# Attention products of a sandwich block: from float32 matmuls to three bf16 products on bf16 pairs

## The chip, the cores and the metric

One Trainium2 chip, all 8 cores, each running the same program on its own 2 of the 16 sequences (2 x 2048 rows of 1024). The metric is device time in microseconds of the slowest core. An engine is named as in the profile: PE is the matmul engine, PEld its weight loads, DVE, ACT and POOL the three elementwise engines, SP the queue that starts DMAs.

## The reference

```python
x = x + layernorm(attn(layernorm(x), wq, wk, wv, wo))
x = x + layernorm(ffn(layernorm(x), theta, phi, theta_noise, phi_noise))

# attn: 16 heads of 64, windows of 256 rows; a window's queries see the window
# before it and their own, masked to the last 256 keys
scores = einsum('bhjqd,bhjkd->bhjqk', q, k2) / sqrt(64)
attn = softmax(where(mask, scores, -inf));  out = einsum('bhjqk,bhjkd->bhjqd', attn, v2)
return out.reshape(B, S, D) @ wo.T

# ffn
real = x @ cos(theta + theta_noise);  imag = x @ sin(phi + phi_noise)
return sqrt(real * real + imag * imag)
```

All inputs and outputs are float32.

## The kernel before

**Layout of the work.** Each core walks 16 blocks of 256 rows (g = 0..15; g = 0 and 8 begin a sequence and have no window before them). Within a block there are 8 steps (s = 0..7), one for each pair of heads. After the last block comes the ffn, block by block. Every large product (K, Q, V and the output projection, and the ffn) is made of three bf16 products (high x high, high x low, low x high) of operands split into a bf16 value and a bf16 remainder (`three`). The split is made when a result leaves PSUM: ACT copies out the bf16 value, then DVE subtracts it from the PSUM value (`scalar_tensor_tensor`) and writes the remainder. Scores and P V are the exception: K, Q (scaled by 0.125), V, the probabilities P and their transposes are float32, and these two products are float32 matmuls.

**One step.** A hand-written order fixes, for every engine, the sequence of its instructions; each engine works through its own sequence in that order, and semaphores join them. A step issues: `transposes` of the P of query half 0; a piece of dense work (`go`); `scores` of the next head pair, query half 0 (`nxt(0)`); dense work; `transposes` of query half 1; dense work; `scores` of half 1 (`nxt(1)`); dense work; `attend`, which is P V of the head pair; dense work. In steps 0 and 1 the dense work is V's second half and the output projection of the block before; in steps 2 to 6 it is K and Q of the next block in half-products of 12 matmuls of 256 columns; in step 7 it is V's first half. Together with a `go`, one entry of `later` is issued: layer norm pieces, and in blocks 1 to 15 the sin and cos of the ffn weights, split as well.

**Scores** (L464). For two heads at a time, each on 64 of the 128 rows of the array, 128 queries against 384 keys, into two of the three PSUM banks of `SB`. In odd blocks the 384 keys lie in one piece, in even blocks in two (256 and 128); in g = 0 and 8 there are only 128 or 256. After it DVE adds the mask on the edges (L479) and takes the maximum (L481) for each head, ACT takes the exponential (L484), DVE the reciprocal of the sum (L489), POOL scales P (L493).

**Transposes** (L505). Three 128 x 128 transposes by PE in float32 for each head into one of two banks `TB`; ACT copies head 0 out to `pt_sb` (L511), DVE head 1 (L514).

**P V** (L541). Two heads, each on 64 of the 128 columns of the array; V is the stationary operand. Four matmuls for each head (256, 256, 128, 128 columns), two of them in g = 0 and 8. It waits for all four copies of the transposes.

**Copies out of PSUM of K, Q and V.** K and Q by ACT (L343), from the two banks `DB` that all dense work of this phase takes in turn; V by DVE (L377), from both banks at once. A bank's next product waits until the copy is done (`bfree`).

Of the kernel before, what the change touches and what calls it, by code (L numbers as in the profile page):

```python
# [7 lines left out]
F32 = mybir.dt.float32  # L8
BF16 = mybir.dt.bfloat16
# [67 lines left out]
def build_nc(seqs=2, nblk=8):  # L77
# [17 lines left out]
    with contextlib.ExitStack() as ctx:  # L95
# [238 lines left out]
        def kq_out(g, m, which, b, t):  # L334
            ac.wait(t, tok.get(("s", g - 1, m)))
            if which == 0:
                o = m * 512 + (g % 2) * 256
                dst = k_sb[:, o:o + 256]
                sc = 1.0
            else:  # L340
                dst = q_sb[:, m * 256:(m + 1) * 256]
                sc = 0.125
            te = ac.inc(lambda e: e.activation(dst, bank[b][:, 0:256], AF.Copy, scale=sc))  # L343
            bfree[b] = (te,)
            tok["kq", which, g, m] = te

        def v_steps(g, nh):
# [3 lines left out]
            def step(k2):  # L351
# [19 lines left out]
                if k2 == 3:  # L371
                    for tt in range(2):
                        b = st["b"][tt]
                        dst = v_sb[:, (g % 2) * 2048 + tt * 1024 + nh * 512:
                                   (g % 2) * 2048 + tt * 1024 + (nh + 1) * 512]
# [3 lines left out]
                        tok["v", g, nh] = te  # L379

# [60 lines left out]
        def scores(g, hp, qs):  # L441
# [16 lines left out]
            t = None  # L458
            for n, (a, b, buf, tk) in enumerate(pieces):
                for e2 in range(2):  # L460
                    lq = q_sb[64 * e2:64 * e2 + 64, hp * 256 + qs * 128:hp * 256 + qs * 128 + 128]
                    o = hp * 512 + buf * 256 + tk
                    rk = k_sb[64 * e2:64 * e2 + 64, o:o + b - a]
# [32 lines left out]
        def transposes(g, hp, qs):  # L496
            ps = tiles(g, qs)
            c0 = ps[0] * 128
            for e2 in range(2):
                u = unit(e2, qs)  # L500
                b = TB[e2]
                pe.wait(tok["p", e2, qs], *bfree[b])
                t = None
                for p in ps:
                    t = pe.inc(lambda e, p=p, u=u, b=b: e.transpose(  # L505
                        bank[b][:, p * 128:(p + 1) * 128], p_sb[:, u + p * 128:u + (p + 1) * 128], eye[:]))
                tok["t", qs] = t
                dst, src = pt_sb[:, u + c0:u + 384], bank[b][:, c0:384]
# [7 lines left out]
                tok["pt", e2, qs] = te  # L516

        def attend(g, hp):
            j0 = g % nblk == 0
            b, h0 = AB, (hp % 2) * 256  # L520
            pe.wait(*(tok["pt", e2, qs] for e2 in range(2) for qs in range(2)))
            pe.wait(tok["v", g, hp // 4], *bfree[b])
            pv, cv = ((g - 1) % 2) * 2048, (g % 2) * 2048
            t = None
# [5 lines left out]
            for n, (vo, a, z, (q0, q1)) in enumerate(plan):  # L530
                for e2 in range(2):
                    lv = v_sb[:, vo + (2 * hp + e2) * DH:vo + (2 * hp + e2 + 1) * DH]
                    base = e2 * 768
                    if q1 - q0 == 256:
                        rp = pt_sb[:, base + a:base + z].rearrange("p (a b) -> p a b", b=256)[:, :, 0:128]
                        out = bank[b][64 * e2:64 * e2 + 64, h0:h0 + 256].rearrange("p (a b) -> p a b", b=128)
                    else:
                        rp = pt_sb[:, base + a:base + z]
                        out = bank[b][64 * e2:64 * e2 + 64, h0 + q0:h0 + q1]
                    t = pe.inc(lambda e, lv=lv, rp=rp, out=out, s=(n == 0), z2=(n == len(plan) - 1):  # L540
                               e.matmul(out, lv, rp, start=s, stop=z2))  # L541
            tok["av", g, hp] = t
# [280 lines left out]

        pbf, ptbf, wbf = p_sb[:].bitcast(BF16), pt_sb[:].bitcast(BF16), wreg[3][:]
        qrt = [((pbf[:, 0:1536], pbf[:, 1536:3072]), (aoh[:], aol[:])),
               ((ptbf[:, 0:1536], ptbf[:, 1536:3072]), (xth[:], xtl[:]))]
        sums = [(wbf[:, 0:8192], wbf[:, 8192:16384]), (k_sb[:].bitcast(BF16), v_sb[:].bitcast(BF16))]
        hold = [v[:, i * 512:(i + 1) * 512] for v, n in ((q_sb, 4), (x_sb, 2)) for i in range(n)]
        T1, T3, T2, T4 = range(4)
# [333 lines left out]
        for g in range(NB):  # L1163
            last = g == NB - 1
            for s in range(HP):
# [209 lines left out]
```

How the kernel before makes its waits and increments, by code:

```python
    def emit(self, eng):  # L67
        for fn, sem, n in self.ops:
            if fn is None:
                eng.wait_ge(sem, n)
            elif sem is None:
                fn(eng)
            else:
                fn(eng).then_inc(sem, n)
```

## Time and profile before

| | us |
|---|---|
| median of 3 runs | 2561.04 (2560.53 to 2561.51) |
| span of the profiled execution, slowest core | 2559.3 |
| spans of the 8 cores | 2553.0 to 2559.3 |
| PE busy in the span | 2506.2 (98%) |
| DVE busy | 1400.9 (55%) |
| ACT busy | 967.5 (38%) |
| POOL busy | 542.6 (21%) |

Of the profiled execution, the page gives the span from the first to the last instruction; what lies around it is not recorded, and the median of the runs is 1.7 us over it. Busy time of PE is not time at its peak: matmuls overlap, and their ends are modelled, so distances between starts say more than durations. A float32 matmul stands in the trace as two instructions, one after the other.

### The profile page before, as it was taken

To read this page: it belongs to the slowest core of one execution; us is meant where nothing else is said; L and a number is where in the kernel's file an instruction comes from. 1 tells how busy PE (TensorE), PEld (TensorE's weight loads), DVE (VectorE), ACT (ScalarE), POOL (GpSimd) and SP (SyncE) were. 2 spreads that over 40 slices of the span, in tenths; PEclk is the share of its full clock that TensorE was granted. 3 is DMA by queue.
4 is the path that set the end of the run, shared out by engine and by line. 5 is a ranking of instruction groups with operands and counts; after the bars stand their busy time and mean duration, and the time that the engine had idled before them with its cause. 6 is when DMAs were issued, how large, how long until landed. Compare 5 with 4: busy or idle time off the path is not lost.

```text
span 2559.3 us, 46990 instructions; the slowest of 8 cores (2553.0 to 2559.3 us)
## 1 busy us (share of the span) xinstructions
PE 2506.2 (98%) x16605; PEld 1533.4 (60%) x16764; DVE 1400.9 (55%) x2804; ACT 967.5 (38%) x2196; POOL 542.6 (21%) x677
## 2 busy tenths in 40 slices
PE   7999999999999999999999999999999999999998
PEld 6656575758575756656675757575744444444443
DVE  6545454546454546455454545464555467667675
ACT  4424242424242425334342424242535233344333
POOL 0212132222122222212121322221222101111111
PEclk9999999999999999999999999999999999999999
DMA  8111121211111122221221211111263645654563
GB/s 266 61 39 62 38 67 34 67 42 59 42 59 43 58 59 75 67 49 60 58 67 34 67 35 66 42 59 42 72 211 93 184 127 147 157 117 133 142 157 79
DMA packets 261671, 213.51 MB, mean 83 GB/s; under 512 B 178240, under 2 KB 227648, under 8 KB 260416
## 3 DMA queue, kind: packets, MB, share of 16 engines
q1 hardware_dynamic: 261440, 210.49, 29.5%
q8 instruction: 138, 2.26, 0.4%
q14 instruction: 93, 0.76, 0.1%
HBM read 117.64 MB, written 50.33 MB: 66 GB/s over the span
## 4 chain that ended last, share of the span: by engine, by line
PE 94%; issue 2%; DVE 2%; ACT 1%; DMA 0%; POOLq 0%; SPq 0%; DVEq 0%; POOL 0%; ACTq 0%
PE pb L324 23%; PE pb L963 20%; PE pb L399 13%; PE pb L365 13%; PE pb L464 8%; PE pb L541 7%; PE pb L505 6%; PE pb L757 3%; PE pb L621 2%; ACT L484 1%; ACT p_sb L484 0%; DVE pt_sb L514 0%; DVE stats L481 0%; DMA mask_s<-mask 0%; DVE pb L479 0%
## 5 line engine op out<-in xcount | busy, mean ns | idle before, releaser
L324 PE MATMUL pb<-xth,wreg 128*128 128x256 bf16 x3840 | 693.2, 273 | 0.3 <-ACT k_sb L343 0.3
L493 POOL TENSOR_SCALAR p_sb<-p_sb,stats 128x384 f32<-128x384 f32 (+2 forms) x512 | 364.3, 723 | 1254.6 <-DVE stats L489 576.1
L484 ACT ACTIVATE p_sb<-pb,stats 128x384 f32<-128x384 f32 (+2 forms) x512 | 286.3, 560 | 752.8 <-DVE stats L481 728.3
L324 PE MATMUL pb<-xtl,wreg 128*128 128x256 bf16 x1920 | 523.3, 273 | 0.0
L324 PEld LDWEIGHTS pb<-xth,wreg 128*128 128x128 bf16 x3840 | 375.2, 98 | 109.3 <-issue 65.2
L479 DVE TENSOR_TENSOR pb<-pb,mask_s 128x256 f32<-128x256 f32 (+1 forms) x512 | 210.1, 410 | 300.3 <-PE pb L464 300.2
L399 PE MATMUL pb<-wreg,aoh 128*128 128x512 bf16 x995 | 302.1, 379 | 3.6 <-issue 2.4
L365 PE MATMUL pb<-wreg,xth 128*128 128x512 bf16 x979 | 295.1, 379 | 9.0 <-issue 4.8
L481 DVE TENSOR_REDUCE stats<-pb 128x1 f32<-128x384 f32 (+2 forms) x512 | 272.8, 533 | 53.9 <-DVE pb L479 1.4
L514 DVE COPY pt_sb<-pb 128x384 f32<-128x384 f32 (+2 forms) x256 | 135.3, 529 | 213.4 <-PE pb L505 212.8
L464 PE MATMUL pb<-k_sb,q_sb 64*128 64x384 f32 (+2 forms) x1408 | 225.1, 419 | 1.2 <-ACT p_sb L484 0.6
L505 PE MATMUL pb<-eye_s,p_sb 128*128 128x128 f32 x1440 | 200.2, 273 | 1.1 <-DVE xtl L252 1.1
L324 PEld LDWEIGHTS pb<-xtl,wreg 128*128 128x128 bf16 x1920 | 188.0, 98 | 19.2
L188 POOL TENSOR_TENSOR stats<-stats,cst_s 128x1 f32<-128x1 f32 (+1 forms) x96 | 57.5, 599 | 667.1 <-DVE stats L185 657.3
L365 PE MATMUL pb<-wreg,xtl 128*128 128x512 bf16 x509 | 192.9, 379 | 0.6
L541 PE MATMUL pb<-pt_sb,v_sb 128*64 128x128 f32 (+1 forms) x1920 | 185.6, 334 | 7.6 <-DVE pt_sb L514 7.5
L399 PE MATMUL pb<-wreg,aol 128*128 128x512 bf16 x488 | 185.3, 380 | 0.9 <-issue 0.3
L505 PEld LDWEIGHTS pb<-eye_s,p_sb 128*128 128x128 f32 x1440 | 167.3, 141 | 22.9 <-issue 4.1
L489 DVE RECIPROCAL stats<-stats 128x2 f32<-128x2 f32 x256 | 42.5, 166 | 251.7 <-ACT p_sb L484 251.7
L541 PEld LDWEIGHTS pb<-pt_sb,v_sb 128*64 128x64 f32 x1920 | 121.8, 137 | 79.9 <-issue 47.3
L365 PEld LDWEIGHTS pb<-wreg,xth 128*128 128x128 bf16 x1024 | 94.7, 98 | 123.6 <-issue 23.4
L399 PEld LDWEIGHTS pb<-wreg,aoh 128*128 128x128 bf16 x1024 | 98.8, 98 | 115.2 <-issue 13.4
(127 smaller groups left out, 3136.9 us busy)
## 6 DMA issues: line engine op xcount, KB each, us to landing
x_sb<-x SPq DMA_DIRECT2D x64, 512.0 KB, 4.5
r_sb<-x SPq DMA_DIRECT2D x32, 512.0 KB, 4.9
x<-r_sb SPq DMA_DIRECT2D x32, 512.0 KB, 2.7
wreg<-x SPq DMA_DIRECT2D x32, 512.0 KB, 7.5
y<-wreg SPq DMA_DIRECT2D x64, 256.0 KB, 3.4
trig<-o_sb SPq DMA_DIRECT2D x64, 128.0 KB, 2.0
sums<-o_sb SPq DMA_DIRECT2D x32, 256.0 KB, 3.2
wreg<-trig SPq DMA_DIRECT2D x4, 2048.0 KB, 20.7
```

Source lines behind the costliest of these rows:

```text
L324: e.matmul(bank[b][:, 0:256], a, r, start=s, stop=z)
L365: z=(kc == 7 and i == 2): e.matmul(bank[b][:], a, r, start=s, stop=z)
L399: f = lambda e, a=a, r=r, i=i: e.matmul(bank[b][:], a, r, start=(i == 0), stop=(i == 23))
L464: t = pe.inc(lambda e, sb=sbk[e2], a=a, b=b, lq=lq, rk=rk: e.matmul(bank[sb][:, a:b], lq, rk, start=True, stop=True))
L479: tm = dv.inc(lambda e, edge=edge, medge=medge: e.tensor_tensor(edge, edge, medge, ALU.add))
L481: tm = dv.inc(lambda e, e2=e2, sc=sc: e.tensor_reduce(stats[:, col + e2:col + e2 + 1], sc, axis=AX.X, op=ALU.max, negate=True))
L484: texp = ac.inc(lambda e, e2=e2, pu=pu, sc=sc: e.activation(pu, sc, AF.Exp, bias=stats[:, col + e2:col + e2 + 1], scale=1.0, accum_out=sta ...
L493: tok["p", e2, qs] = po.inc(lambda e, e2=e2, pu=pu: e.tensor_scalar(pu, pu, stats[:, col + 4 + e2:col + 5 + e2], 1.0, op0=ALU.mult, op1=AL ...
L505: t = pe.inc(lambda e, p=p, u=u, b=b: e.transpose(bank[b][:, p * 128:(p + 1) * 128], p_sb[:, u + p * 128:u + (p + 1) * 128], eye[:]))
L514: te = dv.inc(lambda e, dst=dst, src=src: e.tensor_copy(dst, src))
L541: e.matmul(out, lv, rp, start=s, stop=z2))
L963: e.matmul(bank_[:, c0:c1], a, w, start=s, stop=z, skip_group_check=not first)
```

## The change

K, Q, V and the transposed P are held as pairs of bf16 (value and remainder) in place of float32, in the same number of bytes. Each copy out of PSUM of these four becomes two instructions: ACT writes the bf16 value, then DVE writes the remainder, and the bank is free after both. Scores and P V become three bf16 matmuls each where one float32 matmul stood, accumulated in PSUM; only the last of them reports to a semaphore. P is still float32 in `p_sb` and is transposed by PE in float32. The remaining edits give the same buffers other views of the same bytes, and pass pairs of tokens where one stood.

```diff
@@ kq_out
-                dst = k_sb[:, o:o + 256]
+                dh, dl = k_sb[:, o:o + 256], k_sb[:, 4096 + o:4096 + o + 256]
...
-            te = ac.inc(lambda e: e.activation(dst, bank[b][:, 0:256], AF.Copy, scale=sc))
-            bfree[b] = (te,)
-            tok["kq", which, g, m] = te
+            src = bank[b][:, 0:256]
+            th = ac.inc(lambda e: e.activation(dh, src, AF.Copy, scale=sc))
+            dv.wait(th, tok.get(("s", g - 1, m)))
+            tl = dv.inc(lambda e: e.scalar_tensor_tensor(
+                dl, src, sc, dh, op0=ALU.mult, op1=ALU.subtract))
+            bfree[b] = (th, tl)
+            tok["kq", which, g, m] = (th, tl)
@@ v_steps
-                        dv.wait(last[tt], tok.get(("av", g - 1, 4 * nh + 3)), tok.get("wo_hi"))
-                        te = dv.inc(lambda e, b=b, dst=dst: e.tensor_copy(dst, bank[b][:]))
-                        bfree[b] = (te,)
...
+                        free = [tok.get(("av", g - 1, 4 * nh + 3)), tok.get("wo_stage")]
+                        ac.wait(last[tt], *free)
+                        th = ac.inc(lambda e, b=b, dh=dh: e.activation(dh, bank[b][:], AF.Copy))
+                        dv.wait(th, *free)
+                        tl = dv.inc(lambda e, b=b, dh=dh, dl=dl: e.scalar_tensor_tensor(
+                            dl, bank[b][:], 1.0, dh, op0=ALU.mult, op1=ALU.subtract))
+                        bfree[b] = (th, tl)
@@ scores
-            for n, (a, b, buf, tk) in enumerate(pieces):
-                for e2 in range(2):
...
-                    t = pe.inc(lambda e, sb=sbk[e2], a=a, b=b, lq=lq, rk=rk: e.matmul(
-                        bank[sb][:, a:b], lq, rk, start=True, stop=True))
+            for a, b, buf, tk in pieces:
+                for i, (ql, kl) in enumerate(((0, 0), (0, 1), (1, 0))):
+                    for e2 in range(2):
...
+                        f = lambda e, sb=sbk[e2], a=a, b=b, lq=lq, rk=rk, s=(i == 0), z=(i == 2): \
+                            e.matmul(bank[sb][:, a:b], lq, rk, start=s, stop=z)
+                        if i == 2 and e2 == 1:
+                            t = pe.inc(f)
+                        else:
+                            pe.do(f)
@@ transposes
-                if e2 == 0:
-                    ac.wait(t, tok.get("av_last"))
-                    te = ac.inc(lambda e, dst=dst, src=src: e.activation(dst, src, AF.Copy))
-                else:
-                    dv.wait(t, tok.get("av_last"))
-                    te = dv.inc(lambda e, dst=dst, src=src: e.tensor_copy(dst, src))
-                bfree[b] = (te,)
...
+                ac.wait(t, tok.get("av_last"))
+                th = ac.inc(lambda e, dh=dh, src=src: e.activation(dh, src, AF.Copy))
+                dv.wait(th, tok.get("av_last"))
+                tl = dv.inc(lambda e, dh=dh, dl=dl, src=src: e.scalar_tensor_tensor(
+                    dl, src, 1.0, dh, op0=ALU.mult, op1=ALU.subtract))
+                bfree[b] = (th, tl)
@@ attend
             for n, (vo, a, z, (q0, q1)) in enumerate(plan):
-                for e2 in range(2):
...
+                for i, (vl, pl) in enumerate(((0, 0), (0, 1), (1, 0))):
+                    for e2 in range(2):
+                        o = vo + vl * 2048 + (2 * hp + e2) * DH
+                        lv = v_sb[:, o:o + DH]
+                        base = pl * 1536 + e2 * 768
...
+                        z2 = n == len(plan) - 1 and i == 2
+                        f = lambda e, lv=lv, rp=rp, out=out, s=(n == 0 and i == 0), z2=z2: \
+                            e.matmul(out, lv, rp, start=s, stop=z2)
```

## Rows read from the trace of the kernel before

**Rows 1.** Page, part 1: busy us, share of span, instructions.
```profile
PE 2506.2 (98%) x16605; PEld 1533.4 (60%) x16764; DVE 1400.9 (55%) x2804; ACT 967.5 (38%) x2196; POOL 542.6 (21%) x677
```
**Rows 2.** Page, part 4: chain that ended last, by engine, by line.
```profile
PE 94%; issue 2%; DVE 2%; ACT 1%; DMA 0%; POOLq 0%; SPq 0%; DVEq 0%; POOL 0%; ACTq 0%
PE pb L324 23%; PE pb L963 20%; PE pb L399 13%; PE pb L365 13%; PE pb L464 8%; PE pb L541 7%; PE pb L505 6%; PE pb L757 3%; PE pb L621 2%; ACT L484 1%; ACT p_sb L484 0%; DVE pt_sb L514 0%; DVE stats L481 0%; DMA mask_s<-mask 0%; DVE pb L479
```
**Rows 3.** Waits: engine, line, releaser; us in total, times, longest.
```profile
DVE pb L479 <- PE pb L464: 300.2, 189, 14.1
DVE pt_sb L514 <- PE pb L505: 212.8, 90, 6.4
```
**Rows 4.** Chain in order of time, step 2 of a block: start us, us, what.
```profile
947.30 0.66 PE pb L505 x6
947.96 1.31 PE pb L324 x12
949.27 0.84 PE pb L464 x4
...
951.53 1.45 PE pb L541 x16
```
**Rows 5.** Timeline of PE, one scores (two pieces), one P V: start us, us.
```profile
806.55 0.92 PE L464 MATMUL pb<-k_sb,q_sb 64*128 64x256 f32 x8
807.40 0.39 PE L399 MATMUL pb<-wreg,aol 128*128 128x512 bf16 x1
...
814.30 1.52 PE L541 MATMUL pb<-pt_sb,v_sb 128*64 128x256 f32 x16
815.76 0.39 PE L399 MATMUL pb<-wreg,aol 128*128 128x512 bf16 x1
```
**Rows 6.** Timeline of PE, inside that P V, narrow windows (its 128-column pairs).
```profile
815.33 0.50 PE L541 MATMUL pb<-pt_sb,v_sb 128*64 128x128 f32 x6
815.44 0.39 PE L541 MATMUL pb<-pt_sb,v_sb 128*64 128x128 f32 x4
```
**Rows 7.** Groups by line and form, PE and PEld: count, busy us, mean ns, idle.
```profile
L541 PE MATMUL pb<-pt_sb,v_sb 128*64 128x256 f32 x960 | 132.7, 394 | 7.6 <-DVE pt_sb L514 7.5
L464 PEld LDWEIGHTS pb<-k_sb,q_sb 64*128 64x128 f32 x1408 | 106.8, 185 | 79.5 <-issue 77.4
L399 PEld LDWEIGHTS pb<-wreg,aoh 128*128 128x128 bf16 x1024 | 98.8, 98 | 115.2 <-issue 13.4
```
**Rows 8.** Groups by line and form, copies out of PSUM, DVE and ACT.
```profile
L514 DVE COPY pt_sb<-pb 128x384 f32<-128x384 f32 x224 | 124.0, 554 | 196.9 <-PE pb L505 196.4 <-PE pb L324 0.3 <-issue 0.2
L511 ACT ACTIVATE pt_sb<-pb 128x384 f32<-128x384 f32 x224 | 109.2, 488 | 76.0 <-PE pb L505 73.9
L377 DVE COPY v_sb<-pb 128x512 f32<-128x512 f32 x64 | 42.0, 688 | 20.5 <-PE pb L365 20.5
L556 DVE SCALAR_TENSOR_TENSOR aol<-pb,aoh 128x256 bf16<-128x256 f32 x96 | 40.5, 422 | 19.0 <-ACT aoh L554 14.1 <-PE pb L505 3.0
L554 ACT ACTIVATE aoh<-pb 128x256 bf16<-128x256 f32 x96 | 36.6, 381 | 19.4 <-PE pb L541 19.4
L556 DVE SCALAR_TENSOR_TENSOR aol<-pb,aoh 128x512 bf16<-128x512 f32 x16 | 11.1, 691 | 57.5 <-ACT aoh L554 53.2 <-ACT pt_sb L511 4.3
L554 ACT ACTIVATE aoh<-pb 128x512 bf16<-128x512 f32 x16 | 9.5, 592 | 0.0
```
**Rows 9.** Timeline of DVE, step 2 (949 us) and step 4 (975 us).
```profile
948.96 0.17 DVE L489 RECIPROCAL stats<-stats 128x2 f32<-128x2 f32 x1 [0.87 <-ACT p_sb L484]
949.07 0.81 DVE L193 TENSOR_SCALAR o_sb<-o_sb,stats 128x1024 f32<-128x1024 f32 x1
949.79 0.55 DVE L514 COPY pt_sb<-pb 128x384 f32<-128x384 f32 x1
...
975.18 1.21 DVE L693 SCALAR_TENSOR_TENSOR o_sb<-r_sb,o_sb 128x1024 bf16<-128x1024 f32 x1
976.63 0.55 DVE L514 COPY pt_sb<-pb 128x384 f32<-128x384 f32 x1
```

More of the change, by code:

```diff
@@ L337, in kq_out @@
                 o = m * 512 + (g % 2) * 256
[L338 removed]
+                dh, dl = k_sb[:, o:o + 256], k_sb[:, 4096 + o:4096 + o + 256]
                 sc = 1.0
             else:
[L341 removed]
+                dh, dl = (q_sb[:, n + m * 256:n + (m + 1) * 256] for n in (0, 2048))
                 sc = 0.125
[L343 to L345 removed]
+            src = bank[b][:, 0:256]
[5 more added lines that the diff above has]
+            tok["kq", which, g, m] = (th, tl)
         def v_steps(g, nh):
@@ L447, in scores @@
             turn["s"] += 2
-            pe.wait(tok["kq", 0, g, hp], tok["kq", 1, g, hp], *bfree[sbk[0]], *bfree[sbk[1]])
+            pe.wait(*tok["kq", 0, g, hp], *tok["kq", 1, g, hp], *bfree[sbk[0]], *bfree[sbk[1]])
             pieces = []
@@ L507, in transposes @@
                 tok["t", qs] = t
-                dst, src = pt_sb[:, u + c0:u + 384], bank[b][:, c0:384]
-                if e2 == 0:
-                    ac.wait(t, tok.get("av_last"))
-                    te = ac.inc(lambda e, dst=dst, src=src: e.activation(dst, src, AF.Copy))
-                else:
-                    dv.wait(t, tok.get("av_last"))
-                    te = dv.inc(lambda e, dst=dst, src=src: e.tensor_copy(dst, src))
-                bfree[b] = (te,)
-                tok["pt", e2, qs] = te
+                dh, dl = pt_sb[:, u + c0:u + 384], pt_sb[:, 1536 + u + c0:1536 + u + 384]
+                src = bank[b][:, c0:384]
+                ac.wait(t, tok.get("av_last"))
[4 more added lines that the diff above has]
+                bfree[b] = (th, tl)
+                tok["pt", e2, qs] = (th, tl)
         def attend(g, hp):
@@ L520, in attend @@
             b, h0 = AB, (hp % 2) * 256
-            pe.wait(*(tok["pt", e2, qs] for e2 in range(2) for qs in range(2)))
-            pe.wait(tok["v", g, hp // 4], *bfree[b])
-            pv, cv = ((g - 1) % 2) * 2048, (g % 2) * 2048
+            pe.wait(*(t for e2 in range(2) for qs in range(2) for t in tok["pt", e2, qs]))
+            pe.wait(*tok["v", g, hp // 4], *bfree[b])
+            pv, cv = ((g - 1) % 2) * 4096, (g % 2) * 4096
             t = None
@@ L530, in attend @@
             for n, (vo, a, z, (q0, q1)) in enumerate(plan):
-                for e2 in range(2):
[L532 to L541, printed above, removed]
+                for i, (vl, pl) in enumerate(((0, 0), (0, 1), (1, 0))):
[3 more added lines that the diff above has]
+                        base = pl * 1536 + e2 * 768
+                        if q1 - q0 == 256:
+                            rp = pt_sb[:, base + a:base + z].rearrange("p (a b) -> p a b", b=256)[:, :, 0:128]
+                            out = bank[b][64 * e2:64 * e2 + 64, h0:h0 + 256].rearrange("p (a b) -> p a b", b=128)
+                        else:
+                            rp = pt_sb[:, base + a:base + z]
+                            out = bank[b][64 * e2:64 * e2 + 64, h0 + q0:h0 + q1]
+                        z2 = n == len(plan) - 1 and i == 2
+                        f = lambda e, lv=lv, rp=rp, out=out, s=(n == 0 and i == 0), z2=z2: \
+                            e.matmul(out, lv, rp, start=s, stop=z2)
+                        if z2 and e2 == 1:
+                            t = pe.inc(f)
+                        else:
+                            pe.do(f)
             tok["av", g, hp] = t
@@ L821, in ffn @@
             return out
-        pbf, ptbf, wbf = p_sb[:].bitcast(BF16), pt_sb[:].bitcast(BF16), wreg[3][:]
+        pbf, ptbf, wbf = p_sb[:].bitcast(BF16), pt_sb[:], wreg[3][:]
+        q_f32 = q_sb[:].bitcast(F32)
         qrt = [((pbf[:, 0:1536], pbf[:, 1536:3072]), (aoh[:], aol[:])),
                ((ptbf[:, 0:1536], ptbf[:, 1536:3072]), (xth[:], xtl[:]))]
-        sums = [(wbf[:, 0:8192], wbf[:, 8192:16384]), (k_sb[:].bitcast(BF16), v_sb[:].bitcast(BF16))]
-        hold = [v[:, i * 512:(i + 1) * 512] for v, n in ((q_sb, 4), (x_sb, 2)) for i in range(n)]
+        sums = [(wbf[:, 0:8192], wbf[:, 8192:16384]), (k_sb[:], v_sb[:])]
+        hold = [v[:, i * 512:(i + 1) * 512] for v, n in ((q_f32, 4), (x_sb, 2)) for i in range(n)]
         T1, T3, T2, T4 = range(4)
@@ L1148, in wo_tile @@
                 tile_lo(3, kc, stage)
-                tok["wo_hi"], tok["wo_stage"] = tok["w", 3]
+                tok["wo_stage"] = tok["w", 3][1]
             else:
@@ L1249, in build_nc @@
                 if s == 7 and g == NB - 2:
-                    load_trig([tok["trig_st"], tok["kq", 0, g + 1, 7], tok["kq", 1, g + 1, 7]])
+                    load_trig([tok["trig_st"], *tok["kq", 0, g + 1, 7], *tok["kq", 1, g + 1, 7]])
                 if s == 1 and last:
-                    sp.wait(tok["v", g, 1])
+                    sp.wait(*tok["v", g, 1])
                     load_resid2(0)
```

28 lines of the change are left out of this document (14 added, 14 removed).

## The prediction

> **What bounds the kernel now.** I read the page first: PE is busy 2506 of 2559.3 us, DVE 1401, ACT 968 [rows 1]. The chain of work that ended last then says whether a busy PE is also the path: 94% of the span is PE, and of that scores (L464) hold 8%, P V (L541) 7%, the transposes (L505) 6%; DVE and ACT together hold 3% [rows 2]. So a microsecond that PE saves in these two products is a microsecond of the kernel, as long as DVE and ACT still deliver before PE arrives. How much room they have, the view of waits shows: DVE's own idle time is mostly waiting for PE, 300.2 us ahead of the mask and 212.8 us ahead of the copy of the transposes [rows 3]. The chain in order of time shows one step of a block as PE sees it: transposes 0.66 us, a half-product of K or Q 1.31, scores 0.84, then again dense work, and P V 1.45 [rows 4].
>
> **What PE gains.** A half-product is 12 bf16 matmuls of 256 columns in 1.31 us, 0.109 us each [rows 4], or 0.055 for 128 columns. Inside P V, a float32 instruction of 128 columns takes 815.44 - 815.33 = 0.11, and both heads pass in it (the count of matmuls still running falls from 6 to 4) [rows 6]: per column and instruction, float32 takes twice as long as bf16, and a float32 product has two instructions. So a float32 product costs four bf16 columns, three bf16 products three.
>
> Scores: 807.40 - 806.55 = 0.85 us from its first start to the next dense start [rows 5], and about the same in one piece [rows 4]. Of it 2 x 384 x 0.11/128 = 0.66 is streaming; 0.19 is fixed (the first weights, that nothing hides, and the way out). Three bf16 products stream 3 x 384 x 0.109/256 = 0.49, saving 0.17. A weight load of this line lasts 185 ns, a bf16 one 98 [rows 7]; the first one is exposed, so up to 0.09 more. I take 0.25 per call. The code makes 224 calls of 384 columns (14 blocks x 8 steps x 2) and 32 of 192 on average in blocks 0 and 8 (there 0.17): 56 + 5 = 61 us.
>
> P V: 815.76 - 814.30 = 1.46 [rows 5], of it 2 x 768 x 0.11/128 = 1.32 streaming. After: 3 x 768 x 0.109/256 = 0.98, saving 0.34. 112 calls x 0.34, less 0.02 each for rounding, and 16 of half the size: 36 + 2 = 38 us. The gain is 99 us in all, 6.5 per block (16 x 0.25 + 8 x 0.31).
>
> No row shows a bf16 weight load of 64 rows or of 64 columns, and the new slots of 128 columns last only 0.055 us. From both sides: if loads go by bytes, the float32 pairs of loads that fit in 0.11 today fit in 0.055 as bf16, and all 99 us come; if by columns, a slot of 128 columns stays at 0.11, which takes away 3 x 0.055 per scores of two pieces (96 calls) and the 0.09 of all, some 38 us; were it P V that is held so, 6 x 0.055 per call takes away its 38. A gain over 99 I exclude: the streaming is fixed by the columns. I take 99, since bf16 loads are already about half as long as the float32 ones [rows 7]. The transposes stay as they are.
>
> **What DVE and ACT pay.** Durations from [rows 8]. K and Q: 256 copies stay on ACT, and 256 remainders of 0.42 come to DVE: 108 us. V: 64 copies of 0.69 leave DVE, 64 remainders of 0.69 come, and ACT gains 64 x 0.59 (taken from 256 and 512 columns of L554) = 38. P: DVE's copies go (0.55 for 384), ACT gets as many more (0.49), and DVE does remainders for both heads, 512 of copy length instead of 256: DVE 256 x 0.55 = +141, ACT some +115. DVE gains 249 us, ACT 153. DVE also waits for ACT at each: once per pair of heads 256 x 0.49, 256 x 0.38, 64 x 0.59, up to 260 us. Together 509 of the 513 us in which DVE waits for PE now [rows 3]. If every wait were exposed, DVE would then need nearly all of the old time, and PE's 99 us could hardly be given back; since some waits fall while DVE is busy elsewhere, some of it can. Averages hide where it happens, so I go through a block's steps by the instruction order.
>
> *Step 2* (949 us). Now: reciprocal 948.96, layer norm piece 949.07 (0.81), copy 949.79 to 950.34 [rows 9]; P V comes at 951.5 [rows 4], over 1 us of room. New, in DVE's order: one more remainder of P at the step's start (0.55 long, 0.47 to the next start: the piece of 0.81 at 949.07 is followed after 0.72 [rows 9]), the same chain 0.47 later, then the remainder of K (0.42) ahead of P's two. K's bank is free at about 950.7, and PE, 0.5 sooner by two scores, wants it at 949.6 for the half-product behind the second scores (now 949.27 + 0.84 = 950.1 [rows 4]). Stall 1.15 us. Queued behind K's remainder are P's (needed by P V, 951.6 against 952.1, hidden by this stall) and the next mask.
>
> *Step 4* (975 us; in blocks 1 to 15 the sin and cos of the weights). Already now P V waits for DVE's copy, 7.5 us in all [rows 7]; ahead of that copy stands a remainder of 1.21 us, 975.18, the copy ends at 977.18 [rows 9]. New: by the reciprocal DVE is 1.06 late (an extra remainder of P 0.47, remainders of K/Q that wait for ACT's copies behind a sine), then two remainders of P where one copy stood, 0.49 more: P V 1.55 later, and PE's 0.5 of two scores is lost: 2.05 us.
>
> *Steps 5 and 6* begin with DVE behind: 0.45 each. *V*: both banks come free only after ACT's two copies and DVE's two remainders, 0.6 longer than DVE's copies alone, with PE earlier by 0.5: 0.75 at the next product on these banks, 0.3 at the first output projection. Steps 1, 3 and 7 have room. Per block 1.15 + 2.05 + 0.9 + 1.05 = 5.15 us of the 6.5 gained; 14 blocks 72 us. Blocks 0 and 8 are smaller: 3. In the last block P V follows scores directly in five steps, each bound by DVE: about 5. Sum 80 us.
>
> 2559.3 - 99 + 80 = 2540, in the span of the profiled execution; the median of the runs stands 1.7 us over that span. Forecast 2542 us.
>
> **The rivals.**
>
> *The room suffices.* ACT's copies and DVE's remainders are ready almost everywhere and only the sine step and V stall, 25 us in all: 2559.3 - 99 + 25 + 1.7 = 2487. For it: 513 us of waiting for PE [rows 3]. Against: the waits sit mostly in the output projection's and V's steps, the new work in all.
>
> *Weight loads set the short slots.* 38 us of the gain fail to come (above), PE arrives later, and so about 20 of the 80 us of stalls fail to come too: 2542 + 38 - 20 = 2560, no change. For it: a load shows 98 ns against a slot of 55 [rows 7]. Against: loads overlap each other, as pairs of them do today.
> The Trainium skill, "TensorEngine Tiling (Array Packing)", section "Gotcha 2: Feature Incompatibilities", has column tiling exclude fast weight load; by that P V, not scores, would be the place, and the time this rival's. No trace here shows such a load yet.
> The Trainium skill, "TensorE: Matmul & The Clock Gate", section "Back-to-back issue gap", gives some 81 ns per matmul of 128 columns in a stream of load and matmul pairs; an estimate by it puts about 25 us on the time, two thirds of this rival. The trace of before disagrees for two heads at once: two matmuls in 110 ns [rows 6].
>
> *DVE becomes the path, and the kernel slower.* Place: the five steps of K and Q in a block. If every one is late by the whole new chain (a second copy on ACT 0.49, a second remainder 0.55, a remainder of K or Q 0.42, some 1.6 with what PE has gained by then), a block loses 5 x 1.6 + 1.05 = 9 us against 6.5; 15 blocks: 135 - 99 = 36 more, 2597. It decides from 6.5 us of stall per block on. For it: step 4 is late already. Against: steps 3 and 5 have over a microsecond of room before P V.
>
> **How the numbers follow.** Forecast 0.52, the room suffices 0.13, weight loads 0.18, slower 0.17. A measurement tells 0.2% from no change, 5 us: faster is below 2556. From the forecast nine in ten fall there, the rest mostly within; the weight loads split about a quarter, half, a quarter. Faster 0.52 x 0.9 + 0.13 + 0.04 = 0.64; slower 0.17 + 0.05 = 0.22; same 0.14. The range goes from the first rival to two thirds of the way to the slower one: 2487 to 2580; the forecast's own is 2515 to 2556.
>
> **What would show it.** Scores from first start to the next dense start 0.60 in place of 0.85, P V 1.14 in place of 1.46 (a P V that stays near 1.4 is the weight loads); LDWEIGHTS of both lines near 98 ns. DVE busy about 1600 to 1650, ACT about 1120. PE's share of the chain down, DVE's and ACT's up, with waits of P V on the remainder and of the half-products on the remainders of K and Q of several us per block. Wrong would be: PE idle time in the attention unchanged, or stalls in steps 3 and 7 as large as in step 4.

## The result, and the profile after

The changed kernel takes 2593.5 us (2590.7 to 2594.4) against 2560.8: a ratio of 1.0126, with a 95% interval of [1.0108, 1.0144]. It is 33 us slower. The forecast was 2542, its range ended at 2580, and the outcome lies 3.5 us from the rival on the other side (2597). Every time here and below is the median of the executions in which no die ran at a lower granted clock than the other, and every ratio is against the kernel before on the same chip.

The page after (span 2592.0 us): engines (busy us, share of the span, instructions) and the chain that ended last by engine; the rows of before are [rows 1, 2]:
```profile
PE 2428.3 (94%) x18428; PEld 1502.6 (58%) x18428; DVE 1590.8 (61%) x3316; ACT 1078.6 (42%) x2516; POOL 525.8 (20%) x677
...
PE 80%; DVE 8%; ACT 5%; issue 5%; DMA 1%; SPq 0%; DVEq 0%; ACTq 0%; POOLq 0%; POOL 0%
```
PE is busy 78 us less than before, so the products did become cheaper. But PE's share of the path fell from 94% to 80%, and DVE, ACT and issue took it. The waits say where, with the lines of the changed kernel: K and Q are made at L323 and V at L368, scores at L474, P V at L557; ACT copies and DVE writes remainders at L343 and L345 (K, Q), L524 and L526 (P), L381 and L383 (V); the exp is L497 (engine, line, releaser; us in total, times, longest):
```profile
DVE pb L492 <- PE pb L474: 163.0, 65, 4.9
DVE pt_sb L526 <- ACT pt_sb L524: 131.3, 75, 6.2
...
PE pb L557 <- DVE pt_sb L526: 29.7, 33, 2.4
PE pb L474 <- ACT p_sb L497: 28.9, 23, 1.8
...
PE pb L368 <- DVE q_sb L345: 25.7, 16, 2.1
...
PE pb L323 <- DVE k_sb L345: 18.3, 17, 1.6
...
PE pb L323 <- DVE q_sb L345: 13.7, 16, 1.3
```
PE's five rows add up to 116 us, and three smaller ones at V's product and the output projection bring 14 more. Before, the same places held 12, of them 7.5 ahead of P V [rows 7]. DVE's wait for the scores fell from 300.2 [rows 3] to 163.0, but 131.3 us of waiting for ACT's P copies is new: the room was eaten by waiting between the two copying engines as well as by work.

The groups by line and form (count, busy us, mean ns, idle ahead), beside [rows 7, 8]:
```profile
L526 DVE SCALAR_TENSOR_TENSOR pt_sb<-pb,pt_sb 128x384 bf16<-128x384 f32 x448 | 228.3, 551 | 122.8 <-ACT pt_sb L524 122.5 <-ACT k_sb L343 0.2
...
L524 ACT ACTIVATE pt_sb<-pb 128x384 bf16<-128x384 f32 x448 | 194.7, 491 | 31.7 <-PE pb L518 29.0
...
L557 PEld LDWEIGHTS pb<-pt_sb,v_sb 128*64 128x64 bf16 x2880 | 124.4, 110 | 70.1 <-issue 70.1
...
L474 PEld LDWEIGHTS pb<-k_sb,q_sb 64*128 64x128 bf16 x2112 | 74.4, 94 | 115.9 <-issue 105.4
...
L345 DVE SCALAR_TENSOR_TENSOR q_sb<-pb,q_sb 128x256 bf16<-128x256 f32 x128 | 53.1, 419 | 51.2 <-ACT q_sb L343 50.8
...
L383 DVE SCALAR_TENSOR_TENSOR v_sb<-pb,v_sb 128x512 bf16<-128x512 f32 x64 | 42.0, 688 | 36.4 <-ACT v_sb L381 36.4
```
Every duration of the split is as forecast (0.55, 0.49, 0.42, 0.69). DVE's busy time grew by 190 us and ACT's by 111, less than the 249 and 153 forecast, so it is not more work than expected that cost the time. A load of 64 columns lasts 110 ns, longer than one of 128 columns (94); it cost P V nothing, as the next view shows. The Trainium skill, "TensorEngine Tiling (Array Packing)", section "Gotcha 2: Feature Incompatibilities", has column tiling exclude fast weight load. The 110 ns agree with that, though no run here shows why this load takes longer.

PE in step 4 of a block, from the P V of step 3 to that of step 4 (start us, us, what, idle ahead and its releaser):
```profile
1209.68 1.18 PE L557 MATMUL pb<-pt_sb,v_sb 128*64 128x256 bf16 x24
...
1216.94 0.27 PE L323 MATMUL pb<-xth,wreg 128*128 128x256 bf16 x1 [0.79 <-DVE q_sb L345]
...
1221.96 0.66 PE L474 MATMUL pb<-k_sb,q_sb 64*128 64x384 bf16 x6 [1.59 <-ACT p_sb L497]
1222.55 0.28 PE L323 MATMUL pb<-xth,wreg 128*128 128x256 bf16 x1
...
1225.18 1.18 PE L557 MATMUL pb<-pt_sb,v_sb 128*64 128x256 bf16 x24 [1.14 <-DVE pt_sb L526]
1226.29 0.28 PE L323 MATMUL pb<-xth,wreg 128*128 128x256 bf16 x1
```
Scores last 1222.55 - 1221.96 = 0.59 (forecast 0.60, before 0.85), P V 1226.29 - 1225.18 = 1.11 (forecast 1.14, before 1.46). The three idle times, 3.5 us in this one step, are what took the gain back. DVE in the same stretch:
```profile
1212.24 0.17 DVE L502 RECIPROCAL stats<-stats 128x2 f32<-128x2 f32 x1 [0.87 <-ACT p_sb L497]
1212.34 1.22 DVE L680 TENSOR_TENSOR r_sb<-r_sb 128x1024 f32<-128x1024 f32 x1
...
1216.37 0.42 DVE L345 SCALAR_TENSOR_TENSOR q_sb<-pb,q_sb 128x256 bf16<-128x256 f32 x1 [2.46 <-ACT q_sb L343]
1216.75 1.02 DVE L526 SCALAR_TENSOR_TENSOR pt_sb<-pb,pt_sb 128x384 bf16<-128x384 f32 x2
...
1218.69 0.42 DVE L492 TENSOR_TENSOR pb<-pb,mask_s 128x256 f32<-128x256 f32 x1
...
1222.48 0.17 DVE L502 RECIPROCAL stats<-stats 128x2 f32<-128x2 f32 x1 [1.71 <-ACT p_sb L497]
1222.56 1.21 DVE L713 SCALAR_TENSOR_TENSOR o_sb<-r_sb,o_sb 128x1024 bf16<-128x1024 f32 x1
...
1224.02 1.02 DVE L526 SCALAR_TENSOR_TENSOR pt_sb<-pb,pt_sb 128x384 bf16<-128x384 f32 x2
```
ACT there:
```profile
1213.64 1.28 ACT L688 ACT_TABLE_LOAD   x1 [1.23 <-DVE r_sb L680]
1214.94 1.06 ACT L688 ACTIVATE r_sb<-r_sb 128x1024 f32<-128x1024 f32 x1
1215.90 0.36 ACT L343 ACTIVATE q_sb<-pb 128x256 bf16<-128x256 f32 x1
...
1219.85 1.28 ACT L497 ACT_TABLE_LOAD   x1 [1.60 <-DVE stats L494]
1221.14 0.58 ACT L497 ACTIVATE p_sb<-pb,stats 128x384 f32<-128x384 f32 x1
```
The same places of the same block before, on PE and on DVE:
```profile
1194.36 1.52 PE L541 MATMUL pb<-pt_sb,v_sb 128*64 128x256 f32 x16
...
1207.60 1.52 PE L541 MATMUL pb<-pt_sb,v_sb 128*64 128x256 f32 x16 [0.42 <-DVE pt_sb L514]
```
```profile
1196.12 0.17 DVE L489 RECIPROCAL stats<-stats 128x2 f32<-128x2 f32 x1 [0.87 <-ACT p_sb L484]
...
1205.37 0.17 DVE L489 RECIPROCAL stats<-stats 128x2 f32<-128x2 f32 x1 [1.34 <-ACT p_sb L484]
```
This is one chain through both queues. The reciprocal comes 2.56 us after the P V ahead of it (1212.24 against 1209.68); before it came 1.76 after its own (1196.12 against 1194.36). The sum for the sine (L680) stands behind the reciprocal, the table load and the sine on ACT (L688) behind the sum, Q's copy behind the sine, Q's remainder and P's behind that copy, the next mask and maximum behind those, and the exp behind the maximum (L494). So PE waits three times: for Q's remainder, for the exp that frees the next scores' bank, and for P's remainder.

The second unforeseen place is the end of step 6; ACT, DVE and PE there:
```profile
1255.12 1.06 ACT L216 ACTIVATE xnh<-x_sb 128x1024 bf16<-128x1024 f32 x1 [0.62 <-DVE x_sb L193]
1256.08 0.36 ACT L343 ACTIVATE q_sb<-pb 128x256 bf16<-128x256 f32 x1
```
```profile
1255.54 0.98 DVE L193 TENSOR_SCALAR x_sb<-x_sb,stats 128x1024 f32<-128x1024 f32 x1
1256.55 0.42 DVE L345 SCALAR_TENSOR_TENSOR q_sb<-pb,q_sb 128x256 bf16<-128x256 f32 x1
```
```profile
1257.12 0.59 PE L368 MATMUL pb<-wreg,xth 128*128 128x512 bf16 x2 [1.72 <-DVE q_sb L345]
```
V's product needs the bank of the last Q. Its copy stands behind a layer norm copy on ACT, its remainder behind a layer norm piece on DVE, and PE waits 1.72 us.

The time from one P V to the next in us (median of blocks 1 to 6 and 9 to 12; 3→4 ends with the P V of step 4, 6→7 holds V's first half, 7→0 V's second half and output projection). "No split" is the first experiment, which shows the new products without the stalls; "stall" is what the changed kernel takes beyond it:
```
                 0→1   1→2   2→3   3→4   4→5   5→6   6→7   7→0   block
before         15.14 14.78 12.64 13.24 12.64 13.95 17.89 22.09  122.4
no split       14.29 13.94 11.79 12.63 11.79 13.10 17.05 21.40  116.0
after          14.29 15.19 11.79 15.57 12.30 13.12 18.80 22.28  123.5
stall           0.00  1.25  0.00  2.94  0.51  0.02  1.75  0.88    7.5
forecast        0     1.15  0     2.05  0.45  0.45  0     1.05    5.15
```

### The profile page after: what moved, and what is told of

The parts are those of the page before. It is cut to its first block, busy times and chain, and to the rows that moved or that the text cites. A ratio compares the mean times of both kernels' runs of the same rounds, so it can differ in the third digit from the quotient of the medians.

```text
span 2592.0 us, 52729 instructions; the slowest of 8 cores (2582.9 to 2592.0 us)
## 1 busy us (share of the span) xinstructions
PE 2428.3 (94%) x18428; PEld 1502.6 (58%) x18428; DVE 1590.8 (61%) x3316; ACT 1078.6 (42%) x2516; POOL 525.8 (20%) x677
## 4 chain that ended last, share of the span: by engine, by line
PE 80%; DVE 8%; ACT 5%; issue 5%; DMA 1%; SPq 0%; DVEq 0%; ACTq 0%; POOLq 0%; POOL 0%
PE pb L984 19%; PE pb L323 18%; PE pb L406 13%; PE pb L368 13%; PE pb L557 5%; PE pb L518 4%; PE pb L474 4%; PE pb L777 2%; PE pb L641 2%; ACT pt_sb L524 1%; DVE stats L494 1%; DVE pt_sb L526 1%; ACT p_sb L497 1%; DVE pb L492 1%; DVE q_sb L345 1%
## 5 line engine op out<-in xcount | busy, mean ns | idle before, releaser
L323 PE MATMUL pb<-xth,wreg 128*128 128x256 bf16 x3840 | 692.8, 273 | 32.7 <-DVE k_sb L345 18.3
L497 ACT ACTIVATE p_sb<-pb,stats 128x384 f32<-128x384 f32 (+2 forms) x512 | 286.2, 560 | 789.0 <-DVE stats L494 782.3
L506 POOL TENSOR_SCALAR p_sb<-p_sb,stats 128x384 f32<-128x384 f32 (+2 forms) x512 | 347.8, 691 | 1292.4 <-DVE stats L502 571.5
L323 PE MATMUL pb<-xtl,wreg 128*128 128x256 bf16 x1920 | 523.3, 273 | 0.0
L323 PEld LDWEIGHTS pb<-xth,wreg 128*128 128x128 bf16 x3840 | 375.1, 98 | 115.5 <-issue 66.1
L368 PE MATMUL pb<-wreg,xth 128*128 128x512 bf16 x1024 | 306.2, 381 | 34.8 <-DVE q_sb L345 25.7
L526 DVE SCALAR_TENSOR_TENSOR pt_sb<-pb,pt_sb 128x384 bf16<-128x384 f32 (+2 forms) x512 | 248.1, 526 | 132.0 <-ACT pt_sb L524 131.3
L406 PE MATMUL pb<-wreg,aoh 128*128 128x512 bf16 x1024 | 309.7, 379 | 5.2 <-DVE v_sb L383 5.2
L492 DVE TENSOR_TENSOR pb<-pb,mask_s 128x256 f32<-128x256 f32 (+1 forms) x512 | 209.2, 409 | 163.3 <-PE pb L474 163.0
L494 DVE TENSOR_REDUCE stats<-pb 128x1 f32<-128x384 f32 (+2 forms) x512 | 272.7, 533 | 54.3 <-DVE pb L492 2.0
L524 ACT ACTIVATE pt_sb<-pb 128x384 bf16<-128x384 f32 (+2 forms) x512 | 212.4, 471 | 35.2 <-PE pb L518 32.5
L323 PEld LDWEIGHTS pb<-xtl,wreg 128*128 128x128 bf16 x1920 | 187.9, 98 | 19.2
L368 PE MATMUL pb<-wreg,xtl 128*128 128x512 bf16 x512 | 194.8, 380 | 0.0
L406 PE MATMUL pb<-wreg,aol 128*128 128x512 bf16 x512 | 194.5, 380 | 0.0
L474 PE MATMUL pb<-k_sb,q_sb 64*128 64x384 bf16 (+2 forms) x2112 | 162.4, 274 | 28.9 <-ACT p_sb L497 28.9
L368 PEld LDWEIGHTS pb<-wreg,xth 128*128 128x128 bf16 x1024 | 94.2, 98 | 151.7 <-issue 52.6
L557 PE MATMUL pb<-pt_sb,v_sb 128*64 128x128 bf16 (+1 forms) x2880 | 143.9, 248 | 31.3 <-DVE pt_sb L526 29.7
```

Source lines behind the costliest of these rows:

```text
L323: e.matmul(bank[b][:, 0:256], a, r, start=s, stop=z)
L368: z=(kc == 7 and i == 2): e.matmul(bank[b][:], a, r, start=s, stop=z)
L406: f = lambda e, a=a, r=r, i=i: e.matmul(bank[b][:], a, r, start=(i == 0), stop=(i == 23))
L474: e.matmul(bank[sb][:, a:b], lq, rk, start=s, stop=z)
L494: tm = dv.inc(lambda e, e2=e2, sc=sc: e.tensor_reduce(stats[:, col + e2:col + e2 + 1], sc, axis=AX.X, op=ALU.max, negate=True))
L497: texp = ac.inc(lambda e, e2=e2, pu=pu, sc=sc: e.activation(pu, sc, AF.Exp, bias=stats[:, col + e2:col + e2 + 1], scale=1.0, accum_out=sta ...
```

## The experiments

**1. The products without the split.** Each of Q, K, V and P is copied once, as before (P by ACT and DVE in turns), and every product reads the high half three times; the remainders are left out.
```diff
-            tl = dv.inc(lambda e: e.scalar_tensor_tensor(dl, src, sc, dh, ...))
-            bfree[b] = (th, tl)
+            bfree[b] = (th,)
-            for i, (ql, kl) in enumerate(((0, 0), (0, 1), (1, 0))):
+            for i, (ql, kl) in enumerate(((0, 0), (0, 0), (0, 0))):
```


> Leaves out every remainder: K, Q, V and P are copied out of PSUM by as many instructions on the same engines as in the kernel before (K, Q on ACT, V on DVE, P half and half), in bf16, and the three products read the high value wherever the remainder would stand. PE's work is that of the changed kernel, the copies are those of the kernel before. Theory (the products gain some 99 us, the split of the copies gives back more): 2460 to 2475 us. Rival (the products themselves cost: 1664 more matmul instructions to issue and wait for, so that PE idles whatever the copies do): 2540 or more, with PE's idle time in the attention still above 80 us. DVE busy about 1400, ACT about 965.


Measured 2468.5, ratio 0.9638 [0.9616, 0.966]; the page:
```profile
PE 2419.8 (98%) x18428; PEld 1502.6 (61%) x18428; DVE 1397.9 (57%) x2804; ACT 965.2 (39%) x2196; POOL 542.0 (22%) x677
```
The span falls from 2559.3 to 2467.0: the products bring 92 us of the forecast 99. With the same matmuls and the same loads as the changed kernel, this rules the weight loads out. The 125 us that the changed kernel's span has more (2592.0 - 2467.0) belong to the split.

**2. Which remainders.** One run leaves the remainders of K and Q out (scores read the high halves); the other copies P once, ACT and DVE in turns, and leaves its low half out.
```diff
-            tl = dv.inc(lambda e: e.scalar_tensor_tensor(dl, src, sc, dh, ...))   # K, Q
-            bfree[b] = (th, tl)
+            bfree[b] = (th,)
```


> The changed kernel without the remainders of K and Q (256 DVE instructions of 0.42 us); scores read the high values in their place, with as many matmuls. Theory: the waits in step 2 (1.3 us per block) and ahead of V in step 7 (1.7 us) go, step 4 gets 1 us shorter, about 4 us per block: 2525 to 2545. Rival (P's doubled copies alone carry the loss): 2575 to 2590.

> The changed kernel with P's transposes copied out as before (one copy each, head 0 on ACT, head 1 on DVE, in bf16); P V reads P's high value where its remainder would stand, with as many matmuls. K, Q and V are split as in the changed kernel. Theory (both parts of the split stall PE, each by its own place: K and Q's remainders at the banks in steps 2 and 7, P's in step 4): 2525 to 2545, with the stalls ahead of step 7's V (1.7 us) and in step 2 (about 1 us) still there and step 4's 3.2 us down to 1 or less. Rival (what counts is DVE's sum of work, wherever it stands): DVE has 141 us less than in the changed kernel, a third more off than in the run without K and Q's remainders (108), so 2515 or less, and all stalls shrink alike.


Measured 2539.9, ratio 0.9916 [0.9887, 0.9945], and 2537.1, 0.989 [0.9827, 0.9953]. Each takes away some 55 us, and the work that each takes off DVE is much alike: its busy time falls from 1590.8 to 1502.8 and to 1482.8 (the second run also takes 89 us off ACT). If the parts add, which no run tests, 125 - 54 - 56 = 15 are left for V. In step 4 either run still stalls (14.66 and 14.12 against 12.63), so no one part owns that step. Nor does one own the stretch ahead of V: its stall of 1.75 falls to 0.58 in the first run and to 0.71 in the second, which was expected to leave it.

**3. Half the change.** Only scores (V, P and P V from the kernel before), and only P V (K, Q and scores from the kernel before).


> Scores as three bf16 products with K and Q split; V, P and P V in float32 as before. PE gains 61 us. Theory (K and Q's remainders and P's share the loss, about 4 us per block for K and Q: the bank in step 2, V's banks in step 7, part of step 4): 2545 to 2560. Rival (P's doubled copies alone carry the loss): 2500 to 2515.

> P V as three bf16 products with V and P split; K, Q and scores in float32 as before. PE gains 38 us. Theory (loss shared; P's and V's part is the copy chain ahead of P V in step 4 and V's banks, about 3 us per block): 2555 to 2575. Rival (K and Q's remainders alone carry the loss): 2525 to 2535.


Measured 2555.9, ratio 0.9973 [0.9931, 1.0014], and 2573.6, 1.0046 [1.0028, 1.0064]. Neither half pays: scores give back nearly all of the 61 us forecast for PE (56), P V more than its 38 (51).

**4. The order alone.** First run: the dense product of a step is issued ahead of what waits in `later`. Second run: of the dense pieces of steps with 6 and 7, one more stands ahead of P V.
```diff
-                       if later: later.pop(0)()
-                       run(dense, n)
+                       run(dense, n)
+                       if later: later.pop(0)()
```
```diff
-                per = {..., 6: [1, 1, 1, 1, 2], 7: [1, 2, 1, 1, 2]}
+                per = {..., 6: [1, 1, 1, 2, 1], 7: [1, 2, 1, 2, 1]}
```


> The changed kernel with one order exchanged: where a piece of dense work and a piece of layer norm or sine work are issued together, the dense work (and so the copies out of PSUM that follow it) comes first on every engine. Nothing is left out and no instruction is added. Theory (a copy late behind such a piece holds a bank that PE wants): step 2's 1.3 us and the 1.7 us ahead of V in step 7 go for the most part, step 4 stays: 2550 to 2570. Rival (DVE's sum of work, order does not matter): 2585 to 2600.

> The changed kernel with P V issued one half-product of K or Q (1.31 us) later in steps 2 to 6. Theory (P V waits for P's remainders by less than that in all but step 4): step 4's 3.2 us down by 1.3, step 5's 0.4 gone: 2565 to 2575. Rival (the wait moves to the next bank or to the next scores): 2585 to 2600.


Measured 2589.0, ratio 1.01 [1.007, 1.0129], and 2584.8, 1.0084 [1.0056, 1.0112]; the theory's 20 to 40 us failed to come. In the first, 6→7 fell by 0.8 but 4→5 and 5→6 rose by 0.3 and 0.8, and the last block, from its first P V to its last, went from 94.4 to 102.6. In the second the wait changed its place (waits of the second run, against 29.7 and 28.9 above):
```profile
PE pb L474 <- ACT p_sb L497: 42.8, 25, 2.2
...
PE pb L557 <- DVE pt_sb L526: 6.9, 4, 2.4
```
P V hardly waits any more, and the next scores wait instead. Placing PE's work otherwise does not shorten the chain on DVE and ACT; these two orders brought 5 and 9 us.

**5. Less work on DVE.** First run: the row maximum is left out (the exp takes a constant bias). Second run: the five DVE pieces of each sine chunk are left out (their sines' table loads on ACT stay).
```diff
-                tm = dv.inc(lambda e, ...: e.tensor_reduce(stats[...], sc, axis=AX.X, op=ALU.max, negate=True))
-                    pu, sc, AF.Exp, bias=stats[:, col + e2:col + e2 + 1], ...
+                    pu, sc, AF.Exp, bias=cst[:, 4:5], ...
```


> The changed kernel without the maximum ahead of the exponential (512 DVE instructions of 0.53 us, and what waits for them); the exponential takes the masked scores as they are. All splits stay. DVE has 273 us less, slightly more than the 249 that the change added. Theory (DVE's time in its order is what the stalls come from, whatever the work on it): 2470 to 2500. Rival (the hand-over from ACT's copy to DVE's remainder costs by itself, in latency and in banks held longer): 2530 or more.

> The changed kernel with the five DVE pieces of each sine chunk left out altogether (two remainders of 1.21 us, differences of 0.69, 0.42, 0.42; the high part is stored in their place), so that nothing goes to POOL. Theory (DVE's order ahead of P's remainders and of the next mask sets step 4): step 4's stall of 2.9 us falls to 1.5 or less and step 5 keeps its time, 30 to 45 us in all: 2545 to 2562. Rival (ACT's sine and its two table loads set step 4 alone): step 4 stays within 0.5 us, 2580 or more.


Measured 2502.7, ratio 0.9773 [0.9753, 0.9793], and 2564.9, 1.0015 [1.0005, 1.0026]. The page of the first:
```profile
PE 2424.1 (97%) x18428; PEld 1503.2 (60%) x18428; DVE 1329.5 (53%) x2804; ACT 1076.6 (43%) x2516; POOL 527.1 (21%) x677
```
With all of the split in place and 261 us less on DVE, 91 of the 125 us come back, and each block stalls 1.7 us in place of 7.5. So the hand-over from ACT's copy to DVE's remainder is not the cost by itself (that rival said 2530 or more); the split stalls PE because it stands in one queue with the softmax's chain. Whether DVE's total or the shorter way from scores to exp does it, this run can't tell: the maximum is in both. The sine pieces bring 29 us, just short of the expectation: 3→4 falls to 14.45, 4→5 to the 11.79 of no split, and 1→2 and 6→7 stay.

**6. The split on POOL.** POOL is busy 526 us. ACT copies K and Q once, in float32, which frees the bank as before; POOL makes the halves in SBUF in three instructions. (Scores are then in two pieces in every block with a window before, not in the even ones alone.) Then also V (copied by DVE, split by POOL); the sine's pieces; both; and K, Q and V under the order of the second run of experiment 4.
```diff
-            th = ac.inc(lambda e: e.activation(dh, src, AF.Copy, scale=sc))
-            tl = dv.inc(lambda e: e.scalar_tensor_tensor(dl, src, sc, dh, ...))
+            te = ac.inc(lambda e: e.activation(dst, src, AF.Copy, scale=sc))   # float32
+            t1 = po.inc(lambda e: e.tensor_copy(hi_tmp[:], dst))
+            t2 = po.inc(lambda e: e.tensor_tensor(dl, dst, hi_tmp[:], ALU.subtract))
+            t3 = po.inc(lambda e: e.tensor_copy(dh, hi_tmp[:]))
```
K and Q:


> The changed kernel with K and Q copied out of PSUM once, in float32, by ACT as before, and split afterwards by POOL in SBUF (three POOL instructions of 256 columns each, 256 times); scores always in two pieces in blocks with a window before. PE, ACT and DVE then do for K and Q what they did in the kernel before. Theory: as the run without these remainders, 2530 to 2550, POOL busy 800 to 900 us. Rival (POOL's extra 1 to 1.5 us per K or Q delays P's scaling, and the transposes wait): over 2560.


K, Q and V:


> As the run that splits K and Q on POOL, and V too: V is copied out in float32 by DVE as before, and split on POOL in two halves of 256 columns. Theory: the stalls behind V's banks (0.9 us at its second half, 0.6 at its first) go, about 1.4 us per block on top of that run: 2525 to 2540. Rival (POOL, with some 150 us more, is late with P): over 2550.


The sine's pieces:


> The changed kernel with five DVE pieces of each sine chunk (two remainders of 1.21 us, three differences of 0.69, 0.42, 0.42) moved to POOL. The sum ahead of the sine stays on DVE. Theory (step 4 stalls by 2.9 us per block because P's remainders, and the mask of the next scores, stand behind these pieces in DVE's order): step 4's stall down by about 1.5, 1.6 us of pieces ahead of P's remainders being gone, and what follows in steps 5 and 6 too: 2560 to 2570. Rival (step 4 is set by ACT's sine and table loads, or POOL becomes late with P's scaling): 2580 or more.


All of these:


> K, Q and V split on POOL, and the five sine pieces on POOL as well; P's split stays on ACT and DVE. Theory: both gains add, 2500 to 2525. Rival (POOL at its limit in the sine steps: P's scaling waits behind pieces of 1 to 2.4 us): 2540 or more.


K, Q and V with the later P V:


> K, Q and V split on POOL as in the run that did so, and P V one half-product later in steps 2 to 6. Theory (there P V's wait for P's remainders in step 4 is what is left, 25 us over the span): 2520 to 2535. Rival (as with the changed kernel, what is gained comes back at the next scores, whose bank waits for the exponential): 2538 to 2550.


Measured: K and Q 2552.0, ratio 0.9972 [0.9941, 1.0004]; with V 2542.7, 0.9934 [0.9911, 0.9956]; the sine's pieces alone 2605.5, 1.0172 [1.0149, 1.0195]; all 2557.5, 0.9996 [0.9972, 1.0021]; the later P V 2540.1, 0.9913 [0.9883, 0.9944]. The first two end 2 and 3 us above their theories' ranges, the other three as their rivals said.
K and Q on POOL repeat the steps of the run that had no remainders of K and Q (14.39, 14.66 and 17.62 in 1→2, 3→4, 6→7): POOL's extra 417 us lie beside other work. It still takes 12 us more than that run; some 8 of them lie ahead of the first P V (96.9 against 89.0 us). There DVE waits 12.9 us for a statistic of the layer norm that POOL computes (L189) and that stands behind POOL's splits of the first block's K, the remainders of V's weights stand behind that on DVE, and PE waits 5.1 us for them. V's move takes away the stall in 7→0 (22.28 to 21.41). That run computes the whole of the change and is 51 us faster than it. The sine's pieces on POOL make it worse: 3→4 falls by 1.1, 4→5 rises by 1.3. The waits of that run:
```profile
ACT o_sb L708 <- DMA trig<-o_sb: 45.3, 16, 4.3
...
PE pb L323 <- DVE k_sb L345: 40.7, 27, 3.1
```
and its group for the sine's remainder:
```profile
L713 POOL TENSOR_TENSOR o_sb<-r_sb,o_sb 128x1024 bf16<-128x1024 f32 x32 | 68.1, 2128 | 43.0 <-ACT o_sb L708 40.0 <-ACT k_sb L343 3.0
```
POOL takes 2.13 us for a remainder that takes DVE 1.21. The sine's first half is stored after that remainder, ACT's second sine copy waits for the store (45.3 us, 3.5 in the changed kernel), and K's copy stands behind it. With all on POOL 3→4 is down to 12.9 on six of the cores (14.5 on the two slowest), and 4→5 up to about 13. The later P V brings nothing that these runs can tell.

**7. The half that pays.** Scores as three bf16 products with K and Q split on POOL; V, P and P V stay float32 as before.


> Scores alone as three bf16 products, K and Q split on POOL; P V, V and P in float32 as in the kernel before. PE gains 61 us, and DVE and ACT do what they did before. Theory (the stalls come from DVE's and ACT's added copies alone): 2500 to 2512, below every full version. Rival (POOL's splits delay P's scaling and the transposes): 2530 or more.


Measured 2513.4, ratio 0.9813 [0.9794, 0.9832], 1 us above the expectation: 47 us faster than before, 80 faster than the change, and 42 faster than the run of experiment 3 that has the same products with the split on ACT and DVE. The page, waits and POOL's groups:
```profile
PE 2463.9 (98%) x18236; PEld 1528.0 (61%) x18236; DVE 1404.2 (56%) x2804; ACT 967.1 (38%) x2196; POOL 944.9 (38%) x1445
```
```profile
DVE x_sb L194 <- POOL stats L189: 13.7, 1, 13.7
...
PE pb L551 <- DVE pt_sb L524: 12.5, 17, 1.8
...
PE pb L372 <- DVE wreg L607: 5.2, 1, 5.2
...
PE pb L515 <- POOL p_sb L503: 2.0, 1, 2.0
```
```profile
L348 POOL TENSOR_TENSOR k_sb<-k_sb,hi_tmp 128x256 bf16<-128x256 f32 x128 | 89.1, 696 | 19.0 <-POOL hi_tmp L346 1.7
...
L350 POOL COPY k_sb<-hi_tmp 128x256 bf16<-128x256 bf16 x128 | 71.0, 555 | 17.2 <-POOL k_sb L348 0.5
...
L346 POOL CAST hi_tmp<-k_sb 128x256 bf16<-128x256 f32 x128 | 53.6, 419 | 59.0 <-ACT k_sb L343 54.4 <-ACT pt_sb L521 0.5 <-POOL p_sb L503 0.2
```
DVE and ACT have the work of before [rows 1], and POOL's three take 1.67 us per piece, more than four times ACT's copy. PE waits for what stands behind them only ahead of the first P V: once for V's weights, as in experiment 6, and once for P's scaling on POOL. That P V starts at 97.0 us (before 90.6); from there on no wait of PE names POOL.

## Why the prediction was wrong

- **What bounds the kernel: right.** PE, with DVE and ACT close enough behind to take over.
- **What PE gains: right.** 92 for 99 us; scores 0.59 for 0.60, P V 1.11 for 1.14.
- **Weight loads: fell.** Loads of 110 ns stand in P V, and its slots are as short as forecast (experiment 1).
- **The failed step: "What DVE and ACT pay", whose sum of 80 us measured 125.** Steps 2, 5 and V's own banks were right or near (1.25 for 1.15, 0.51 for 0.45, 0.88 for 1.05), step 6's 0.45 did not come. Two terms were mis-sized. *Step 4* was 2.05 and measured 2.94. Its "1.06 late" by the reciprocal ahead of P's copies measured 1.79 in the block shown: within the step the lateness came nearly as forecast (10.24 us from the first reciprocal to the second against 9.25, so 0.99), but the step was entered 0.80 us late (2.56 against 1.76), which the sum has nowhere. That lateness ran through the sine into the exp and the next scores, a wait (28.9 us in all) that I had not looked for. The other parts were right: from the second reciprocal to P V 0.47 more for a forecast 0.49, and PE 0.61 earlier for 0.5. *Before V* was nothing ("steps 1, 3 and 7 have room") and measured 1.75: I priced the banks that V frees and not the one that it needs, whose remainder stands last in two queues (25.7 us). In the 13 full blocks with a window before, step 4 makes 37 us for 27 and the stretch ahead of V 24 for none, together 35 of the 45 us missing. Blocks 0 and 8 lose 10.7 where 3 were forecast, which I did not follow; the last block lost 6.4 and not 10.
- **The sine's place.** The text ahead of the result has the sines in blocks 1 to 15. By the kernel's order and ACT's rows they lie in blocks 1 to 14, one piece in step 4 of each, and in blocks 7 and 14 a second one in step 6. There 5→6 stalls by 3.1 and 3.9 us, which no term had; the median of step 6 shows 0.02.
- **Against the stated signs.** Steps 1 and 3 had room, as said; step 7 had not. DVE's 1591 us and ACT's 1079 lie below the signs' 1600 to 1650 and 1120, and the loads of P V lasted 110 ns and not near 98. The slower rival came within 3.5 us, and its price of over 6.5 us a block was met (7.5), but not by its place: not five steps late by 1.6 each, but steps 2, 4 and 7 by 1.25, 2.94 and 1.75. That its total fits is luck.
- **The range.** Its upper end lay under the rival's 2597, against which the room in steps 3 and 5 was held. That room was there (stalls of 0.00 and 0.51), and the kernel was slower all the same, by steps 4 and 7.
- **Open.** Whether ACT's second copy or DVE's second remainder of P weighs more, and DVE's total against the length of its chain (experiment 5). DVE's total alone does not set the time: 51 us less on DVE brought 29 without the sine's pieces, 55 less brought a loss of 12 with these pieces on POOL, and 261 less brought 91 without the maximum.

## What to carry to other kernels

Here the faster product, whose operands must be split, paid only where the split of K and Q lay on an engine off the softmax's chain: that split cost some 55 us on DVE and ACT, and some 12 on a POOL that is slower at it, most of them ahead of the first P V. When work is put into in-order queues, price it in the order of the queue, with the lateness that a step inherits, and for every bank ask who needs it next as well as who frees it. Here, exchanging the order of PE's own work for the most part moved such a wait to another instruction.

## What the runs showed of the hardware

- P V as three bf16 products for two heads, 12 matmuls of 256 columns and 12 of 128, each with a 64-column load of 110 ns, runs in 1.11 us from its first start to the next dense start. At the 0.109 us of a 256-column matmul [rows 4] its columns alone would take 0.98 if the two heads pass together, so the loads are hidden.
- POOL splits 128x256 from SBUF in 0.42 + 0.70 + 0.56 us, where ACT and DVE take 0.38 + 0.42 out of PSUM.
